# Cosine attention: projections as one plain f32 product instead of three f32r products of split operands

## The edit

The halves and everything that makes them go: the weights are loaded straight into f32 tiles, ScalarE's copy of the transposed rows is the only one, and each piece is one f32 product. The waits follow. The diff:

```diff
@@ -1365,8 +1365,8 @@
     with ExitStack() as ctx:
         mem = Memory(nc, ctx)
         sb, ps, sem = mem.sb, mem.ps, mem.sem
-        w_qk = [sb(f"c_w_qk{n}", [D, 2 * CINNER], F32R) for n in ("_high", "_low")]
-        w_v = [sb(f"c_w_v{n}", [D, CINNER], F32R) for n in ("_high", "_low")]
+        w_qk = sb("c_w_qk", [D, 2 * CINNER])
+        w_v = sb("c_w_v", [D, CINNER])
 
 
         w_out = sb("c_w_out", [P, PAIRS, D])
@@ -1380,7 +1380,7 @@
 
         expert_rows = sb("c_expert_rows", [P, TILES * TOP_K, D])
         xn = expert_rows[:, 0:TILES, :]
-        xnT = [[sb(f"c_xnT{i}{n}", [D, SEQ], F32R) for n in ("_high", "_low")] for i in range(2)]
+        xnT = [sb(f"c_xnT{i}", [D, SEQ]) for i in range(2)]
         raw = [sb(f"c_raw{i}", [P, SEQ]) for i in range(RAWS)]
         square = [sb(f"c_square{i}", [P, SEQ]) for i in range(2)]
         norm2 = [sb(f"c_norm2{i}", [P, BANK_HEADS]) for i in range(2)]
@@ -1398,7 +1398,6 @@
 
         probs = [sb(f"c_probs{i}", [P, TILES, 2, SEQ]) for i in range(2)]
 
-        w_qk_in, w_v_in = probs[0][:, 0:2, :, :].rearrange("p t o k -> p (t o k)"), probs[1][:, 0, :, :].rearrange("p o k -> p (o k)")
 
         key_scale = [sb(f"c_key_scale{i}", [P, TILES, CHEADS]) for i in range(2)]
         tile_sums = sb("c_tile_sums", [P, 2, SEQ])
@@ -1417,8 +1416,6 @@
 
         ln = LayerNorm(mem, "c_ln")
         w_loaded, set_up = sem("c_w_loaded"), sem("c_set_up")
-        w_high_ready, w_ready = sem("c_w_high_ready"), sem("c_w_ready")
-        xnT_high_ready = sem("c_xnT_high_ready")
         limited, scale_ready, shifted, shift_ready = sem("c_limited"), sem("c_scale_ready"), sem("c_shifted"), sem("c_shift_ready")
         xnT_made, xnT_ready, bias_added = sem("c_xnT_made"), sem("c_xnT_ready"), sem("c_bias_added")
         tile_made, raw_ready, square_ready = sem("c_tile_made"), sem("c_raw_ready"), sem("c_square_ready")
@@ -1433,7 +1430,7 @@
         places_ready, gates_ready, gathered = sem("c_places_ready"), sem("c_gates_ready"), sem("c_gathered")
         best_added, both_added = sem("c_best_added"), sem("c_both_added")
 
-        loads = [(w_qk_in, w["qkv"][:, 0:2 * CINNER]), (w_v_in, w["qkv"][:, 2 * CINNER:]),
+        loads = [(w_qk[:, :], w["qkv"][:, 0:2 * CINNER]), (w_v[:, :], w["qkv"][:, 2 * CINNER:]),
                  *((w_out[odd * CHD:(odd + 1) * CHD, :, :],
                     w["out"].rearrange("c (p o) d -> o c p d", o=2)[odd][0:CHD, :, 0:D]) for odd in range(2)), (b_out[:, :], w["b_out"].partition_broadcast(P)),
                  (log_scale[:, :], w["log_scale"].partition_broadcast(P))]
@@ -1584,11 +1581,7 @@
                             above_zero(dve, xnT_made, after)
                             ln.normalise(nc, dve, rows_of(after), xn, after)
                             if b is None:
-                                prepare_weights()
-                        if after is not None and s == TURN_STEP:
-                            low, high = xnT[1 - par][1], xnT[1 - par][0]
-                            dve.wait_ge(xnT_high_ready, after + 1)
-                            nc.vector.tensor_tensor(low[:, :], ps_front[:, :], high[:, :], ALU.subtract).then_inc(xnT_ready, 1)
+                                prepare_scales()
 
                 def add_expert(b, k):
 
@@ -1606,14 +1599,9 @@
                     dve.wait_ge((best_added, both_added)[k], b + 1)
                     nc.vector.tensor_copy(ln.carrier[:, :], gates_now[:, 0:1])
 
-                def prepare_weights():
+                def prepare_scales():
 
                     dve.wait_ge(w_loaded, 16 * len(loads))
-                    for i, (part, whole) in enumerate(((w_qk, w_qk_in), (w_v, w_v_in))):
-                        nc.vector.tensor_copy(part[0][:, :], whole).then_inc(w_high_ready, 1)
-                        dve.wait_ge(w_high_ready, i + 1)
-                        nc.vector.tensor_tensor(part[1][:, :], whole, part[0][:, :], ALU.subtract).then_inc(w_ready, 1)
-
                     nc.vector.tensor_scalar(log_scale[:, :], log_scale[:, :], LOG_MAX_SCALE, None, ALU.min).then_inc(limited, 1)
                     dve.wait_ge(scale_ready, 1)
                     nc.vector.tensor_scalar(unit_scale[:, :], scale[:, :], UNIT ** -2, None, ALU.mult).then_inc(shifted, 1)
@@ -1686,8 +1674,6 @@
                 act.wait_ge(scale_ready, 1)
                 act.wait_ge(shift_ready, 1)
 
-                act.wait_ge(w_ready, 2)
-
                 def piece_to_sbuf(b, bb, par, i):
 
                     pairs, tokens, is_key = place(i)
@@ -1738,7 +1724,7 @@
                                                  ACT.Copy).then_inc(v_ready, 1)
                         if after is not None and s == TURN_STEP:
                             act.wait_ge(xnT_made, after + 1)
-                            nc.scalar.activation(xnT[1 - par][0][:, :], ps_front[:, :], ACT.Copy).then_inc(xnT_high_ready, 1)
+                            nc.scalar.activation(xnT[1 - par][:, :], ps_front[:, :], ACT.Copy).then_inc(xnT_ready, 1)
 
                 pipeline(act, step)
 
@@ -1747,13 +1733,6 @@
                 mm = nc.tensor.matmul
                 pe.wait_ge(w_loaded, 16 * len(loads))
                 pe.wait_ge(set_up, 3)
-                pe.wait_ge(w_ready, 2)
-
-                def in_parts(out, left, right):
-
-                    mm(out, left[0], right[0], start=True, stop=False)
-                    mm(out, left[0], right[1], start=False, stop=False)
-                    return mm(out, left[1], right[0], start=False, stop=True)
 
                 def scores(bb, par, s, half):
 
@@ -1827,8 +1806,8 @@
                     else:
                         last_step_left(b, bb, s)
                     t, g = i // QK_BANKS, i % QK_BANKS
-                    in_parts(ps_front[:, :], [part[:, t * P:(t + 1) * P] for part in source],
-                             [part[:, g * 512:(g + 1) * 512] for part in w_qk]).then_inc(tile_made, 1)
+                    mm(ps_front[:, :], source[:, t * P:(t + 1) * P], w_qk[:, g * 512:(g + 1) * 512], start=True, stop=True)\
+                        .then_inc(tile_made, 1)
 
                 def turn_piece(after, b, bb, s):
 
@@ -1878,8 +1857,8 @@
                                 pe.wait_ge(qkT_ready, QK_TILES * b + s + 1)
                             elif s > 1:
                                 pe.wait_ge(v_ready, V_BANKS * bb + TILES + t)
-                            in_parts(ps_front[:, :], [part[:, t * P:(t + 1) * P] for part in source],
-                                     [part[:, half * 512:(half + 1) * 512] for part in w_v]).then_inc(v_made, 1)
+                            mm(ps_front[:, :], source[:, t * P:(t + 1) * P], w_v[:, half * 512:(half + 1) * 512],
+                               start=True, stop=True).then_inc(v_made, 1)
                         if after is not None and s == TURN_STEP:
                             pe.wait_ge(ln.ready, after + 1)
                             if b is not None:
```

## The computation

```
qkv = x @ w_qkv                      # x: 512 x 128 a batch, w_qkv: 128 x 3072
q, k, v = jnp.split(qkv, 3, axis=-1) # 16 heads of 64
qn = q / jnp.maximum(jnp.linalg.norm(q, axis=-1, keepdims=True), EPS)
kn = k / jnp.maximum(jnp.linalg.norm(k, axis=-1, keepdims=True), EPS)
cos_dots = jnp.einsum('bhid,bhjd->bhij', qn, kn) * scale
attn = jax.nn.softmax(cos_dots, axis=-1)
out = jnp.einsum('bhij,bhjd->bhid', attn, v)
return out.transpose(0, 2, 1, 3).reshape(b, n, -1) @ w_out + b_out
```

## Baseline

| | before |
|---|---|
| median of 3 runs | 4623.67 us (4615.31 to 4627.09) |
| profiled execution, its own time / its span | 4617.29 / 4615.5 us |
| busy over the span: TensorE, VectorE, ScalarE, GpSimd | 87%, 70%, 49%, 39% |
| 1850 to 2050 us: TensorE, VectorE, ScalarE, GpSimd | 189.33, 155.89, 113.23, 106.09 us of 200 |
| 2650 to 2850 us: TensorE, VectorE, ScalarE, GpSimd | 193.25, 153.47, 114.11, 108.57 us of 200 |
| granted TensorE clock: 1500 to 1650 us, 1650 to 3450 us | 0.75, 0.99 to 1.00 |
| 1650 to 3400 us: TensorE waiting for the low half of the rows | 4.9 us in 14 waits |

### Its profile

One profiled execution on the slowest core, in us unless ns is written; L12 is line 12 of the kernel. 1 busy time (PEld: TensorE's weight loads), 2 busy tenths in 40 slices (PEclk: granted clock), 3 DMA queues, 4 the chain that ended last, 5 costly groups with the idle time before them and its releaser, 6 DMA issues. The chain is left out here.

```text
span 4615.5 us, 70998 instructions
## 1 busy us (share of the span) xinstructions
PE 4002.0 (87%) x24296; PEld 2398.7 (52%) x24408; DVE 3213.3 (70%) x4707; ACT 2255.0 (49%) x3512; POOL 1823.0 (39%) x1341
## 2 busy tenths in 40 slices
PE   3877777877997699999999999999985888779999
PEld 1444444444897333333333333333325777679998
DVE  4555555545222477777777777777768999879998
ACT  1444444457664355555555555555542322235554
POOL 1000000004700755555555555555404555434444
PEclk9999999999999699999999999999997999989999
DMA  3111111122322000000000000000001000000000
GB/s 72 30 30 30 29 28 27 31 95 91 118 76 83 8 5 5 5 5 5 5 5 5 5 5 5 6 5 5 1 19 46 0 0 0 0 23 8 8 8 9
DMA packets 87457, 108.77 MB, mean 24 GB/s; under 512 B 14529, under 2 KB 59585, under 8 KB 86593
## 3 DMA queue, kind: packets, MB, share of 16 engines
q1 hardware_dynamic: 78994, 88.34, 8.1%
q0 software_dynamic: 8192, 16.79, 1.3%
HBM read 41.13 MB, written 37.75 MB: 17 GB/s over the span
## 5 line engine op out<-in xcount | busy, mean ns | idle before, releaser
L1709 ACT ACTIVATE c_probs<-c_ps_scores,c_shift,c_key_scale 128x512 f32<-128x512 f32 x1024 | 740.1, 773 | 662.1 <-PE c_ps_scores L1765 662.1
L443 DVE TENSOR_REDUCE a_neg_max<-a_ps_max 128x1 f32<-128x384 f32 (+3 forms) x704 | 428.0, 637 | 308.4 <-PE a_ps_max L571 304.4
L1542 POOL TENSOR_TENSOR c_square<-c_raw 128x512 f32<-128x512 f32 x256 | 287.6, 1123 | 802.0 <-ACT c_raw L1722 801.7
L1765 PE MATMUL c_ps_scores<-c_queries,c_keys 64*128 64x512 f32 x2048 | 579.7, 643 | 15.4 <-issue 15.4
L1779 PE MATMUL c_ps_out<-c_probs,c_v 128*64 128x512 f32 x2048 | 555.7, 621 | 1.2 <-DVE c_outT L1672 1.1
L1549 POOL TENSOR_TENSOR c_inverse<-c_norm,c_power 128x8 f32<-128x8 f32 x256 | 554.3, 2165 | 0.6 <-DVE c_norm L1632 0.6
L1666 DVE RECIPROCAL c_rsum<-c_ps_sum 128x512 f32<-128x512 f32 x128 | 429.7, 3357 | 140.3 <-PE c_ps_sum L1789 139.5
L504 ACT ACTIVATE a_probs<-a_ps_st 128x768 f32<-128x768 f32 x256 | 207.2, 809 | 431.5 <-PE a_ps_st L584 429.9
L1765 PEld LDWEIGHTS c_ps_scores<-c_queries,c_keys 64*128 64x128 f32 x2048 | 154.3, 185 | 374.6 <-ACT c_probs L1709 206.3
L2057 POOL TENSOR_TENSOR d_expd<-d_expd,d_total 128x1024 f32<-128x1024 f32 x128 | 244.7, 1912 | 233.7 <-DVE d_total L2098 233.7
L569 PE MATMUL a_ps_max<-a_heads_k,a_heads_q 128*128 128x128 bf16 (+3 forms) x1006 | 274.9, 309 | 64.3 <-DVE a_neg_max L443 47.8
(11 more groups left out here) (277 smaller groups left out, 8510.4 us busy)
## 6 DMA issues: line engine op xcount, KB each, us to landing
a_heads_q<-a_parts_q SPq DMA_DIRECT2D x192, 64.0 KB
a_heads_k<-a_parts_k SPq DMA_DIRECT2D x192, 64.0 KB
b_sorted_rows<-b_nothing SPq DMA_DIRECT2D x46, 256.0 KB, 3.1
b_w_in<-b_sorted_rows SPq DMA_DIRECT2D x46, 256.0 KB, 2.9
routed_given<-b_w_in SPq DMA_DIRECT2D x46, 256.0 KB, 2.0
out_dram<-x_rows SPq DMA_DIRECT2D x64, 64.0 KB, 1.5
b_w_in<-in_w_W SPq DMA_DIRECT2D x1, 2048.0 KB, 10.2
b_w<-in_w_W SPq DMA_DIRECT2D x8, 256.0 KB
```

The lines of the kernel that those rows point to most:

```text
L443: nc.vector.tensor_reduce(neg_max[:, qt, h:h + k], ps_max[:, u % 2, 0:k * cols].rearrange("p (h c) -> p h c", c=cols), AX.X, ALU.max, nega ...
L1542: nc.gpsimd.tensor_tensor(square[i % 2][:, :], raw[i % RAWS][:, :], raw[i % RAWS][:, :], ALU.mult).then_inc(square_ready, 1)
L1709: nc.scalar.activation(probs[pair % 2][:, kt, odd, :], ps_scores[:, 2 * half + odd, :], ACT.Exp, bias=shift[:, h:h + 1], scale=key_scale[p ...
L1765: last = mm(ps_scores[:, 2 * half + odd, :], keys[par][own, pair, kt * P:(kt + 1) * P], queries[par][own, pair, :], start=True, stop=True)
```

## Measured

Run time went up by 0.85%.

| | before | after |
|---|---|---|
| median (6 runs each) | 4622.01 us (4615.31 to 4627.09) | 4660.02 us (4655.35 to 4668.78) |
| ratio, 95% interval | | 1.0085 [1.0073, 1.0098] |
| profiled execution, its own time / its span | 4617.29 / 4615.5 us | 4661.01 / 4659.0 us |

The account below looks back on a forecast made before the run. TensorE was taken to set the pace of the cosine stage: +45 for dearer pieces, -6 weight split, -6 row-split waits, +3 first steps = +36 us on 4623.67, about 4659 us, range 4625 to 4685.

Parts of the forecast that it names:

- The step that was under-sized: Cosine stage, 384 projection pieces: each grows by 0.07 to 0.14 us, 27 to 54 us more, about 45 likeliest.
- The step that was right: Cosine stage: removing the splits gives back 6 us once for the weights and about 6 us for the transposed rows.
- The term with the wrong sign: the fill: Cosine stage's first steps, where nothing hides a piece and the clock is partly low: some 3 us lost again.
- The prediction's strongest rival: Dense stream: weight load hides, pieces cost only f32 pace; 384 pieces save 27 us, about 4585 us; chance of faster 0.10.

Follow-up runs that it names:

- the high halves alone: The kernel before with only the first (high by high) of each projection piece's three f32r products, splits kept: 4462.38 us, against 4619.58 on the same chip.

## Looking back

### Why the prediction was right, and which term of it was off

The prediction was 4659 us; 4660.02 was measured. The mechanism held: TensorE sets the pace of the cosine stage, the products got dearer, and the splitting that went gave a little back. The agreement to one microsecond is partly luck, because errors cancelled. The prediction added 45 us for the dearer products of all pieces (a piece is 128 rows by 512 columns of a projection) and 3 us more for the first ones, 48 in all; they cost 57.8. The pieces in the steady stretch cost more than forecast, the first ones less. And the medians came out 7 us closer together (38.0) than the stage that changed had grown by (45.3; the forecast was 36), and the kernel before came out 1.7 us lower over six runs than over the three that the prediction started from. The sum forecast was 0.8% of the time: the chance of 0.73 for slower fits it only where so small a slowdown is counted as one.

**The main cause.** In the cosine stage TensorE sets the pace, and one f32 product of 128 by 128 by 512 takes it longer than three f32r products of the same shape. From the start of a piece to the next work it was 0.89 us with three f32r products and 1.05 us with one f32 product, in 24 pieces for each of 16 batches. That TensorE's time sets the end was tested both ways: with each f32 product issued twice the changed kernel took 4973.4 us instead of 4660.02, and with one of the three f32r products alone the kernel before took 4462.38 instead of 4619.58. The price of the products alone was measured by keeping the old splitting of weights and rows in place and exchanging only the products: the cosine stage grew by 57.8 us, 0.15 us a piece. Removing the splitting gave back 12.5 us of it in that stage (2029.26 to 2016.78 us), which leaves 45.3.

**What a piece is made of.** Issuing each f32 product twice made the piece 1.91 us instead of 1.05, so the product's own pace is 0.86 us. With one of the three f32r products alone the piece took 0.43 us instead of 0.89, so an f32r product's pace is 0.23. Three of those are 0.69 us, against 0.86: a difference of 0.17, near the growth of the piece (0.16 in the timeline, 0.15 as the mean of all 384). An f32 product thus takes as long as 3.7 f32r products, and the split form issues only three: the product of the two low halves is left out, so the two forms do not add up quite the same sum. What is left in each form is nearly the same: 1.05 - 0.86 = 0.19, 0.89 - 0.69 = 0.20, 0.43 - 0.23 = 0.20. This rest is paid once a piece and not once a product, and so it cancels. What takes this time, at the change from and to the products around it, was not separated.

The Trainium skill, page "FP8 and Floating Point Precision", section "TensorE Precision Notes", says that a true f32 product takes four passes through the array. An estimate from that page's four passes, if a pass takes a cycle for each of 512 columns at 2.4 GHz (the granted clock was 0.99 to 1.00 of full speed here), is 4 x 512 / 2.4 GHz = 0.853 us. The trace agrees with it: 0.86 us.

**The step that was under-sized.** The prediction took the price of a piece from the same product in the first stage, 0.96 to 1.03 us, and so put the growth at 0.07 to 0.14 us a piece, 45 us in all as the likeliest and 54 at most. Here the piece takes 1.05 us, and the products cost 57.8. In the first stage the price went with what stood next: from 121 us on, each of the 14 pieces with a bf16 product behind it took 0.96 us, and each of the 14 with an f32 product behind it 1.03. One of the first kind, in the kernel before:

```profile
654.67 1.12 PE L685 MATMUL a_ps_misc<-a_xnT,a_wq 128*128 128x512 f32 x2 [0.48 <-ACT a_xnT L493]
655.63 0.22 PE L569 MATMUL a_ps_max<-a_heads_k,a_heads_q 128*128 128x128 bf16 x1
```

In the cosine stage f32 products follow, so 1.03 was the nearer price; it would have given 54 us. The 45 us were 0.117 us a piece. With the splitting kept and only the products exchanged, the 46 pieces of the entry (up to the start of the second batch) and of the next two batches, in which the pipeline fills, cost 2.1 us, and the 338 behind them 55.7, or 0.165 each.

**The step that was right.** The splitting lay on the path, in the size forecast. VectorE's split of the weights at the entry was predicted at 6 us; put back alone, it made the entry 6.6 us longer (29.29 to 35.85 us). The wait for the low half of the rows was predicted at 6 us for all batches from 4.9 us in 14 of them; put back, the split made the stage behind the entry 5.9 us longer. VectorE as a whole was busy for only 70% of the span, yet these few microseconds counted in full: TensorE had nothing else to do while they ran.

**The term with the wrong sign: the fill.** For the first steps of the stage, where nothing hides a piece and the clock is partly low, the prediction added 3 us on top of the 45, and named no row for them. The 46 pieces there cost 2.1 us in all, less than the 5.4 that 0.117 us each would make without any addition. The first ones did grow by more than later ones; the granted clock over the entry was 0.50, the lower of its two levels (1.2 GHz). They came one every 2.76 us after and one every 2.33 before. These are the first two of each, before and after, in the timelines of TensorE:

```profile
1507.63 0.79 PE L1754 MATMUL c_ps_front<-c_w_qk_high,c_xnT_high 128*128 128x512 f32 x1 [1.50 <-DVE c_xnT_low L1591]
...
1509.96 0.79 PE L1754 MATMUL c_ps_front<-c_w_qk_high,c_xnT_high 128*128 128x512 f32 x1 [0.69 <-ACT c_raw L1722]
```

```profile
1503.11 2.07 PE L1809 MATMUL c_ps_front<-c_w_qk,c_xnT 128*128 128x512 f32 x2 [1.24 <-ACT c_xnT L1727]
...
1505.87 2.08 PE L1809 MATMUL c_ps_front<-c_w_qk,c_xnT 128*128 128x512 f32 x2 [0.69 <-ACT c_raw L1708]
```

But in the batch behind them the granted clock was the higher, the longer the pieces. Here is the first of the two batches in which the pipeline fills, before, after, and in the changed kernel with each product issued twice (start and end, length, then busy us of TensorE, of its weight loads, of VectorE, ScalarE and GpSimd with the number of instructions, the granted clock, the DMA share and GB/s):

```profile
1514.93:1582.15 67.22, 40.45 (x127) 26.37 (x127) 29.76 (x73) 20.88 (x36) 55.83 (x46) 0.58 0.03 8
1511.26:1580.00 68.74, 45.18 (x110) 19.35 (x110) 29.20 (x72) 21.47 (x37) 55.89 (x46) 0.67 0.03 8
1516.64:1586.32 69.68, 49.27 (x148) 21.60 (x146) 27.76 (x72) 21.06 (x36) 55.87 (x46) 0.94 0.03 8
```

Some 19 products more, 16 us at their later pace, lengthened this batch by 0.9 us. TensorE waits there for other engines in every form (23.6 us after, 20.4 with each product twice), but these waits shrank by only 3.2 us, and TensorE was busy for only 4.1 us more; so most of the added time was made up by TensorE's work running at the higher clock. The length of the pieces is not all that moves it: with the splitting put back, and the pieces as after, the clock of this batch was 0.78, and what made it rise earlier there was not tried. In the second of the two batches the clock was 1.00 in both, and the doubled products cost their full price, 20.1 us (113.80 to 133.86).

**The way it could have ended faster, and why it did not.** The prediction's strongest rival was that, in a dense stream, the piece would cost only the pace of the f32 product, 0.82 us, and so less than the 0.89 of before. The pace is indeed near that, 0.86 us for a product behind its twin. But a piece is one product between scores and attention products, and the 0.19 us at its ends stays. Comparing the pace of one with the whole piece of the other was the flaw in that rival: pace against pace it is 0.86 to 0.69, piece against piece 1.05 to 0.89.

**Where the rest of the difference lies.** The stage grew by 45.3 us, the medians by 38.0. In the two profiled executions (43.5 us apart) the stages ahead of the cosine stage were 2.1 us longer after, with the same code, and the last stage 3.9 us shorter. The runs of the changed kernel spread over 13 us, those of before over 12, and the interval of the ratio reaches from 34 to 45 us, so the medians do not resolve the 7 us between the two.

### What to carry to other kernels

Where TensorE sets the pace, count its time by the pace of each product and not by the number of products: three f32r products of 512 columns took 0.69 us and one f32 product 0.86, so splitting operands into f32r halves was the cheaper way to multiply, as long as the splitting itself is rare (here 6.6 us once and about 0.4 us a batch) and the missing product of the low halves can be borne. Read a price from start to start between the same neighbours as it will have, and compare like with like, pace with pace or piece with piece; a price from another stage, low by 0.05 us on the likeliest figure, came to 16 us over the 338 pieces behind the fill. Work of an engine that is not the bottleneck still counts in full where the engine that sets the pace has nothing else to do meanwhile.

### What the runs showed that was not expected

The last stage, whose source the change does not touch, came out in two lengths, in one trace of each kernel: 1164.2 us before, 1164.7 with the split put back and 1164.6 with the high halves alone, but 1160.3 in the changed kernel and 1161.6 with each product twice (from the last addition of the cosine stage, at 3451.33 us before and 3498.75 after, to the end of the span). Part of it is in its second half, where TensorE is busy for 99.6 of 100 us in the two shorter ones and for 99.0 in the three longer ones. The two that are shorter are the two without the split, but whether another execution of the same kernel would give the same length, and what would link the split to a later stage, was not tried and stays open. It makes 4.4 of the 20.8 us by which putting the split back lengthened the whole kernel.
